# Three single PSUM banks each for maxima and scores in the attention stage, and the scan's last columns copied by VectorE

### Which function is being tuned?

```python
h = tok(x)                                  # gated 3x3 unfold mixer, 8 images of 56*56 tokens, 64 channels
h = concat([cls_tok, h], axis=1)            # 3137 tokens
h = h + mamba_both_ways(layernorm(h))       # selective scan, 16 states, 128 inner channels, 2 directions
h = h + attn_and_experts(layernorm(h))
# in the scan, per token:      h = exp(dt*A) * h + dt * B_t * u_t ;   y = sum over states of h * C_t
# in the attention (4 heads of 16, 2 key/value heads, causal):
scores = einsum('bhtd,bhsd->bhts', q, k) / sqrt(16); scores = where(causal, scores, -1e30)
att = softmax(scores); y = einsum('bhts,bhsd->bhtd', att, v)
# then top-2 of 8 experts with SiLU gates
```

### What does the change do?

In the attention `ST` becomes three single banks and `MX` three banks, still eight banks in all. Tiles and scores count through the rings; where one image follows the other, the count of the ring jumps, and `back` gives how far back the last user of the bank lies. The exponential is taken per head, over 512 columns instead of 1024, with a signal each. In the scan the copy of the last column moves from ScalarE to VectorE, where it stands between the input term and the scan of a state (two copies after a state of GpSimd's).

```diff
@@ -526,10 +526,7 @@
             return sum(m not in ON_POOL for m in range(n))
 
         def carries(b, u, n):
-
-            if u >= Q * 2 - 2:
-                return (b * (U - 2) + (U - 2)) * S
-            return b * (U - 2) * S + (u * S + n + 1)
+            return b * (U - 2) * S + u * S + n + 1
 
         wl = 0
         with nc.Block() as block:
@@ -867,18 +864,10 @@
                     act.activation(dst, dt[k][:], ACT.Exp,
                                    scale=a_neg[k][:, n:n + 1]).then_inc(dA_r, 1)
 
-                def keep_carry(w, u, n):
-                    act.wait_ge(h_r, w * S + n + 1 + H_0)
-                    act.activation(carry[u % 2][:, n:n + 1], hs[n % KB][:, N - 1:N], ACT.Copy).then_inc(car_r, 1)
-
                 def unit(b, u, first, last):
                     w, q = b * U + u, u // 2
                     for n in range(S):
                         decay(w, u, n)
-                        if n >= 4 and u < U - 2:
-                            keep_carry(w, u, n - 4)
-                        if n < 4 and 0 < u < U - 1:
-                            keep_carry(w - 1, u - 1, S - 4 + n)
                         if n == 1 and u % 2 == 0 and not (first and u <= 2):
                             act.wait_ge(o_w, b * Q + (q - 1) + O_0)
                             act.wait_ge(res_stored[q % 2], b * (Q // 2 * 32) + ((q - 2) // 2 * 32 + 32))
@@ -969,10 +958,15 @@
                         dve.wait_ge(dB_r, w * NDVE + before(n + 1) + B_0)
                         terms = (dA[n % 4][:], PB[n % 2][:, 0:N])
                     dve.wait_ge(hc_r, v + 1 - KB + HC_0)
-                    if u > 0:
-                        dve.wait_ge(car_r, (carries(b, u, n - KB) if n >= KB else carries(b, u - 1, n + S - KB)) + CAR_0)
+                    if u > 1:
+                        dve.wait_ge(car_r, carries(b, u - 2, n) + CAR_0)
                     dve.tensor_tensor_scan(hs[n % KB][:], *terms,
                                            0.0 if u < 2 else carry[k][:, n:n + 1], ALU.mult, ALU.add).then_inc(h_r, 1)
+
+                def keep_carry(w, u, n):
+                    if u < U - 2:
+                        dve.wait_ge(h_r, w * S + n + 1 + H_0)
+                        dve.tensor_copy(carry[u % 2][:, n:n + 1], hs[n % KB][:, N - 1:N]).then_inc(car_r, 1)
 
                 def gate(w, c, u):
                     dve.wait_ge(y_w, w * S + S + Y_0)
@@ -984,6 +978,12 @@
                     for n in range(S):
                         if n not in ON_POOL:
                             input_term(w, u, n)
+                            if n == 0 and u > 0:
+                                keep_carry(w - 1, u - 1, S - 1)
+                            if n > 1 and n - 1 in ON_POOL:
+                                keep_carry(w, u, n - 2)
+                            if n > 0:
+                                keep_carry(w, u, n - 1)
                         if n == LAG and not (first and u == 0):
                             if u > 0:
                                 gate(w - 1, b * Q + (u - 1) // 2, u - 1)
@@ -1101,7 +1101,15 @@
     NT = [len(t) for t in TILES]
     TOFF = [sum(NT[:j]) for j in range(NJ)]
     NTI = sum(NT)
-    assert NSI % 4 == 0 and NTI % 2 == 0
+    assert NSI % 4 == 0
+    RING = 3
+
+    def ring(par, i, n):
+        return (par * n + i) % RING
+
+    def back(par, i, n):
+        wrapped = 2 * n % RING
+        return RING if par or i >= wrapped else wrapped
 
     MTS = [n - 6 for n in NS]
 
@@ -1242,8 +1250,8 @@
         rec = sb("rec", [P, 512])
         Y = sb("Y", [P, 512])
         x2 = [sb(f"x2{k}", [P, 4, C]) for k in range(2)]
-        ST = [ctx.enter_context(nc.psum_tensor(f"at_ST{k}", [P, 2, 512], F32)) for k in range(2)]
-        MX = [ctx.enter_context(nc.psum_tensor(f"at_MX{k}", [P, 512], F32)) for k in range(2)]
+        ST = [ctx.enter_context(nc.psum_tensor(f"at_ST{k}", [P, 512], F32)) for k in range(RING)]
+        MX = [ctx.enter_context(nc.psum_tensor(f"at_MX{k}", [P, 512], F32)) for k in range(RING)]
         PO = ctx.enter_context(nc.psum_tensor("at_PO", [P, 512], F32))
         MI = ctx.enter_context(nc.psum_tensor("at_MI", [P, 512], F32))
 
@@ -1405,9 +1413,9 @@
                 def tile(gb, par, j, n):
                     i, h, c, w = TILES[j][n]
                     m = gb * NTI + (TOFF[j] + n)
-                    pe.wait_ge(mx_r, m + 1)
+                    k, d = ring(par, TOFF[j] + n, NTI), back(par, TOFF[j] + n, NTI)
+                    pe.wait_ge(mx_r, m - d + 1 + 3)
                     diag = 512 * c + w == P * (i + 1)
-                    k = (TOFF[j] + n) % 2
                     mm = pe.matmul(MX[k][:, 0:w], QS[par][0:96, h, i * P:i * P + P],
                                    KS[par][0:96, h // 2, 512 * c:512 * c + w], start=True, stop=not diag)
                     if diag:
@@ -1420,28 +1428,28 @@
                     g = b * NSI + (SOFF[j] + e)
                     if e == 0 and hh == 0:
                         pe.wait_ge(m_in, (b * NJ + (j + 1)) * 32)
-                    if hh == 0:
-                        pe.wait_ge(e_r, g + 1)
-                    k2 = (SOFF[j] + e) % 2
+                    i = 2 * (SOFF[j] + e) + hh
+                    k, d = ring(par, i, 2 * NSI), back(par, i, 2 * NSI)
+                    pe.wait_ge(e_r, 2 * g + hh - d + 1 + 4)
+                    dst_bank = ST[k]
                     h = 2 * kv + hh
                     for n, (k, off) in enumerate(blocks):
                         if off is None:
-                            dst, a, w = ST[k2][:, hh, n * P:n * P + P], 512 * j, P
+                            dst, a, w = dst_bank[:, n * P:n * P + P], 512 * j, P
                             diag, dd = k == NB - 1, n * P
                         else:
-                            dst, a, w = ST[k2][:, hh, off:512], 512 * j + off, 512 - off
+                            dst, a, w = dst_bank[:, off:512], 512 * j + off, 512 - off
                             diag, dd = k >= 4 * j, off
                         mm = pe.matmul(dst, KS[par][:, kv, k * P:k * P + P], QS[par][:, h, a:a + w],
                                        start=True, stop=not diag)
                         if diag:
-                            mm = pe.matmul(ST[k2][:, hh, dd:dd + P], identb[:], mask_k[:], start=False, stop=True)
-                    if hh == 1:
-                        mm.then_inc(st_w, 1)
+                            mm = pe.matmul(dst_bank[:, dd:dd + P], identb[:], mask_k[:], start=False, stop=True)
+                    mm.then_inc(st_w, 1)
 
                 def times_v(b, par, j, e):
 
                     s = b * NJ + j
-                    pe.wait_ge(e_r, b * NSI + (SOFF[j] + e + 2 + 2))
+                    pe.wait_ge(e_r, b * (2 * NSI) + 2 * (SOFF[j] + e + 2) + 4)
                     if e == 0:
                         pe.wait_ge(o_r, s + 1)
                     blocks = STEPS[j][e][1]
@@ -1565,14 +1573,15 @@
                     act.wait_ge(m_in, s * 32 + 32)
                     act.activation(m1[:, 0:W[t.j]], MI[0:NH, 0:W[t.j]], ACT.Copy).then_inc(mi_r, 1)
 
-                def exponential(b, j, e):
+                def exponential(b, par, j, e):
                     g = b * NSI + (SOFF[j] + e)
-                    act.wait_ge(st_w, g + 1)
                     act.wait_ge(pv_w, g + 1)
                     blocks = STEPS[j][e][1]
                     a, z = (0, P * len(blocks)) if blocks[0][1] is None else (blocks[0][1], 512)
-                    act.activation(E[(SOFF[j] + e) % 4][:, :, a:z], ST[(SOFF[j] + e) % 2][:, :, a:z], ACT.Exp,
-                                   scale=SC).then_inc(e_r, 1)
+                    for hh in range(2):
+                        act.wait_ge(st_w, 2 * g + hh + 1)
+                        act.activation(E[(SOFF[j] + e) % 4][:, hh, a:z], ST[ring(par, 2 * (SOFF[j] + e) + hh, 2 * NSI)][:, a:z], ACT.Exp,
+                                       scale=SC).then_inc(e_r, 1)
 
                 def take(b, j):
                     s = b * NJ + j
@@ -1585,7 +1594,7 @@
                     for j in range(NJ):
                         for e in range(NS[j]):
                             s = SOFF[j] + e
-                            exponential(b, j, e)
+                            exponential(b, par, j, e)
                             if e == MTS[j] + 1 and not (last and j == NJ - 1):
                                 nj = (j + 1) % NJ
                                 first_max(Task(where, b, f"MT{nj}"), b * NJ + j)
@@ -1620,7 +1629,7 @@
 
             @block.vector
             def _(dve):
-                for s_, n_ in ((n_pool, 9), (n_dve, 3), (r_pool, 3), (e_r, 2), (pv_w, 4), (mx_r, 2), (fin, 3), (o_r, 1), (y_r, 1),
+                for s_, n_ in ((n_pool, 9), (n_dve, 3), (r_pool, 3), (e_r, 4), (pv_w, 4), (mx_r, 3), (fin, 3), (o_r, 1), (y_r, 1),
                                (x2_out[0], 16), (x2_out[1], 16)):
                     dve.sem_inc(s_, n_)
                 dve.memset(raw[:], 0.0)
@@ -1678,9 +1687,9 @@
```

(4 more changed lines are left out.)

### What did one profiled run look like?

How to read it: one execution, slowest core, us unless ns; L and a number is a source line. 1 busy time by engine, 2 the same in 40 slices (tenths; PEclk the granted TensorE clock), 3 DMA queues, 4 the chain that set the end, 5 groups by cost and what they waited for, 6 DMA issues and landing times. The chain is left out here.

```text
span 7393.8 us, 108466 instructions
## 1 busy us (share of the span) xinstructions
PE 6511.3 (88%) x32797; PEld 2866.3 (39%) x32797; DVE 5640.0 (76%) x7505; ACT 4055.6 (55%) x5480; POOL 3118.5 (42%) x2209
## 2 busy tenths in 40 slices
PE   8878888888888888884898989898989998999999
PEld 3334444444444444442233333333333332333333
DVE  3339999999999999994878777777777784667676
ACT  4446666666666666661355545455555555445454
POOL 2118888888888888884101020201111100111111
PEclk9989999999999999996799999999999999999999
DMA  7515655555555556653010100001010100000000
GB/s 112 80 50 196 206 199 195 199 199 196 197 195 198 192 197 198 199 192 70 7 23 12 20 20 18 14 17 22 10 23 9 23 4 15 17 18 19 18 18 15
DMA packets 383757, 667.15 MB, mean 90 GB/s; under 512 B 251874, under 2 KB 261802, under 8 KB 382986
## 3 DMA queue, kind: packets, MB, share of 16 engines
q1 hardware_dynamic: 377162, 647.10, 29.1%
q0 software_dynamic: 3840, 12.85, 1.1%
q10 hardware_dynamic: 2176, 0.34, 0.0%
HBM read 591.41 MB, written 38.85 MB: 85 GB/s over the span
## 5 line engine op out<-in xcount | busy, mean ns | idle before, releaser
L1681 DVE TENSOR_REDUCE at_pm<-at_MX 128x1 f32<-128x512 f32 (+3 forms) x2912 | 1710.1, 625 | 458.3 <-PE at_MX L1411 342.5
L1574 ACT ACTIVATE at_E<-at_ST 128x1024 f32<-128x1024 f32 (+1 forms) x1472 | 1339.7, 923 | 1222.7 <-PE at_ST L1434 828.6
L1028 POOL TENSOR_TENSOR mb_hc<-mb_hs,mb_cs 128x785 f32<-128x785 f32 x1024 | 1746.0, 1714 | 393.2 <-DVE mb_hs L974 346.7
L735 PE MATMUL mb_PY<-mb_hc,mb_ident 128*128 128x512 f32 (+1 forms) x4096 | 1529.8, 510 | 0.0
L1411 PE MATMUL at_MX<-at_KS,at_QS 96*128 96x512 bf16 (+3 forms) x2912 | 1083.9, 376 | 195.1 <-DVE at_pm L1681 139.9
L974 DVE TENSOR_TENSOR_SCAN mb_hs<-mb_dA,mb_carry,mb_PB 128x785 f32<-128x785 f32 x576 | 1065.5, 1850 | 133.2 <-DVE mb_PB L958 97.1
L735 PEld LDWEIGHTS mb_PY<-mb_hc,mb_ident 128*128 128x128 f32 x4096 | 761.8, 197 | 630.6 <-issue 523.2
L1434 PE MATMUL at_ST<-at_QS,at_KS 98*128 98x512 bf16 (+3 forms) x3488 | 947.1, 332 | 39.7 <-DMA at_QS<-at_m 38.8
L958 DVE TENSOR_TENSOR mb_PB<-mb_du,mb_PB 128x785 f32<-128x785 f32 x768 | 738.2, 961 | 72.9 <-PE mb_PB L722 61.6
L1454 PE MATMUL at_PO<-at_E,at_V 128*32 128x512 f32 (+3 forms) x6976 | 723.2, 502 | 16.7 <-ACT at_O L1581 14.6
L1411 PEld LDWEIGHTS at_MX<-at_KS,at_QS 96*128 96x128 bf16 x2912 | 286.2, 99 | 1163.1 <-DVE at_pm L1681 979.4
(11 more groups left out here) (252 smaller groups left out, 8328.9 us busy)
## 6 DMA issues: line engine op xcount, KB each, us to landing
mb_cs<-scratch_bc_rows SPq DMA_DIRECT2D x512, 785.0 KB, 4.4
mb_bs<-scratch_bc_rows SPq DMA_DIRECT2D x256, 392.5 KB, 4.4
tok_img<-in_x_dram SPq DMA_DIRECT2D x16, 784.0 KB, 14.1
at_QS<-at_parts SPq DMA_DIRECT2D x192, 52.0 KB, 2.2
at_QS<-at_parts SPq DMA_DIRECT2D x192, 48.0 KB, 2.1
at_X<-scratch_h SPq DMA_DIRECT2D x8, 800.0 KB, 5.6
mo_x<-scratch_x SPq DMA_DIRECT2D x50, 128.0 KB, 2.4
mo_h<-scratch_h SPq DMA_DIRECT2D x50, 128.0 KB, 2.5
```

The source lines that it names most:

```text
L735: mm = pe.matmul(PY[:, lo:hi], ident[:], hc[n % KB][:, lo:hi], start=False, stop=n == S - 1, skip_group_check=True)
L1028: pool.tensor_tensor(hc[n % KB][:], hs[n % KB][:], cs[:, n % KB, :], ALU.mult).then_inc(hc_r, 1)
L1574: act.activation(E[(SOFF[j] + e) % 4][:, :, a:z], ST[(SOFF[j] + e) % 2][:, :, a:z], ACT.Exp, scale=SC).then_inc(e_r, 1)
L1681: dve.tensor_reduce(pm[:, i % 4, h, c:c + 1], MX[(TOFF[j] + n) % 2][:, 0:w], AX.X, ALU.max).then_inc(mx_r, 1)
```

### What were the times without the change?

| what | value |
|---|---|
| time, median of 3 (lowest to highest) | 7414.97 us (7412.10 to 7416.42) |
| the profiled execution's own time, its span | 7395.69 us, 7393.8 us |
| busy share of the span | PE 88%, DVE 76%, ACT 55%, POOL 42% |
| 700 to 3200 us (scan): busy of 2500 us | PE 2186, DVE 2294, ACT 1625, POOL 2153 |
| 4000 to 6000 us (attention): busy of 2000 us | PE 1791, DVE 1511, ACT 1064, POOL 273 |
| row maxima by VectorE, all | 2912, 1710.1 us busy, 458.3 us idle before them |
| exponentials of scores by ScalarE, all | 1472, 1339.7 us busy, 923 ns each |
| copies of last columns by ScalarE, in 1000 us of the scan | 266, 187 ns each |

### Did it help?

The kernel now needs 2.3% less time.

The changed kernel takes 7237.49 us (median of 4 runs, 7232.82 to 7245.78) beside 7413.53 us before (7397.04 to 7416.42 in the same comparison). The ratio is 0.9768, with a 95% interval from 0.9751 to 0.9785: 176 us faster. Of the two profiled executions, that of after has a span of 7243.9 us beside 7393.8, so the traces hold 150 us of it.

A forecast was written before the change was run, and what follows sets the result against it. No engine was taken as full in the attention; TensorE, issuing in order, waits for a free maximum bank. 7415 us less 140 gives about 7275 us, other terms cancelling or near zero; expected between 7140 and 7410 us.

The forecast's parts named there:

- main point: Attention: a third maximum bank removes about 0.19 us of TensorE waiting in each of 736 pairs, about 140 us.
- the cost of having three score banks instead of four: Attention: the fourth score of a pair must wait for the exponential of the first; taken as cancelled, so no net time.
- irregular gains: Attention: what the third maximum bank gains in irregular places, such as around the reciprocals; set equal to the three score banks' cost.
- One term of that step: Attention: four exponentials of 512 columns at 0.597 us each take 2.4 us of a pair's 3.15, so ScalarE keeps pace.
- neither a gain nor a cost: Scan: moving the column copy to VectorE brings no real gain or cost, between 30 us won and 20 us lost.
- The step that failed: Scan: the copy now stands in the pause that the scan makes anyway after its input term.

### Why was the prediction right in its main point, and what it missed?

The third maximum bank is the cause of the result. With it taken away alone, and the three single score banks kept, the attention went from 2540.6 us back to 2672.0 us, and the stretch before its first exponential from 55.4 to 70.6 us: 147 us together. About 3 us of this are TensorE's clock and not the bank: it was at the lower of its two levels for 180.9 us of the attention in the changed kernel and for 187.7 us there. The prediction said that VectorE, which takes the maxima, starves while TensorE multiplies by V and holds TensorE up right after, and that a third bank removes 0.19 us of waiting from each of 736 pairs of steps, 140 us in all. In the pair it was read from, 3.15 us became 2.85 us, more than foretold, since an earlier, smaller wait in the same pair also went (a tile that came 0.29 us after its scores now comes 0.22 us after them); averaged over all pairs it was 131.4 / 736 = 0.18 us. The mechanism and the size were right. A full pair is now bound by TensorE's own issue: no gap between scores and tiles is left.

The Trainium skill says in its page Perfetto Trace Analysis, section Matmuls, that independent groups of matmuls should rotate through different PSUM banks, so that the emptying of one overlaps the matmuls of the next. This trace agrees, with the 0.30 us of the pair beside it. It also shows that all eight banks were in use before and after, and that which work gets them decided the time.

The prediction let the cost of having three score banks instead of four cancel against irregular gains. The cost is there, and it was given back by something else than foretold. With two maximum banks, three score banks took 23.2 us more than four in the attention, of which 8.8 us (61.0 against 52.2) lie in the last image's stretch of 48 steps without tiles, where TensorE is idle 0.32 us per pair until the first bank is free. In the stretch of 48 steps of the other seven images, which is full of tiles, it was 70.42 against 69.71 us, 5 us in all. The rest is the clock's: TensorE had the lower level for 187.7 us with three banks and for 170.7 us with four, and half of the difference is 8.5 us. With that taken out, three score banks cost 14.7 us, two maximum and three score banks take as long as the attention of before (2578.1 us beside 2575.5 to 2578.4 in four executions), and two and four take 2563.4 us. So what the smaller ring costs, single banks with one exponential each gave back. The attention and the stretch before its first exponential together gained 132 us, beside the 140 us foretold.

One term of that step was mis-sized: four exponentials of 512 columns were put at 2.4 us of ScalarE per pair, from 0.597 us each, but in a row they take 2.06 us, as each starts 0.48 us after the one before. VectorE's four tiles were put at 2.7 us in the same way, and take 2.40 us in a row in the pair, before and after. Two of 1024 columns in a row took 1.98 us. So one exponential per head costs ScalarE next to nothing: with four single score banks and two maximum banks the attention took 2648.8 us beside 2657.4 us before. The Trainium skill says in Perfetto Trace Analysis, section Optimizing Scalar/DVE Operations, that the profiled latency of an instruction holds about twice the data-access overhead that keeps the engine busy, as the half that acknowledges the write overlaps with the next instruction. The trace agrees in kind, with 0.60 us shown and 0.48 us taken; the factor of two can't be read off these rows.

For the scan stage the prediction expected neither a gain nor a cost, within 30 us won and 20 us lost. It gained 18 us (2799.4 to 2781.0), inside that bound, and with the new scan alone the kernel was 19 us faster. That it fell inside is in part luck, as the reason given was wrong. The step that failed was to take the pause between input term and scan for a fixed one that the copy merely fills. Its length was set by register instructions that work out the values of the waits: two of them made it 0.28 us, one 0.19 us, none 0.09 us. With the copies and the wait for them left out altogether, the pause was 0.19 us nearly everywhere and the stage 40 us shorter. So the wait for ScalarE's copy cost an instruction of 0.09 us at each such scan, even where the copy was long done. The first of the eight images shows that it was this instruction and not the copies themselves: its code has constants in the waits and no register instruction there, the pause was 0.09 us in every kernel, and the image took 334.1 us before and 333.6 us without copies. Copies on VectorE that nobody reads, added to the kernel before, made the stage 9.5 us shorter though ScalarE kept its own.

The change still has that wait, except in unit 1 of an image's eight (a unit is 785 tokens of one direction). It gains because in states 8 to 15 of units 0 to 5 the wait for GpSimd's product has no register instruction any more: the trace shows it there as a plain wait, together with that for the input term and under it. The code gives a likely reason, which no run tests: from state 8 on that wait compares with the value that VectorE's new copy, eight states before, has already worked out for its own wait. Only a little over half of what the pauses save (30 us with the new scan, 17 with unread copies) reaches the stage. With the new scan 11 us of it are lost elsewhere on VectorE, and why is open.

The total came out at 7237 us, beside 7275 us foretold, within the range. Of the 38 us between, 18 are the scan's. The other 20 are found in no stage: the two profiled executions differ by only 150 us, and the two halves of the change, timed alone, gained 141 and 19 us. They are no more than the interval of the comparison (159 to 185 us of gain) leaves open.

### What carries over to other kernels?

When an engine that issues in order feeds two others through PSUM banks, look at the longest burst in which it feeds neither, and at who waits right after it: that consumer gets the spare bank. A split of one instruction on two banks into two on one bank each is what can free that bank, and costs little where instructions of the consumer overlap in a row; but look for stretches in which the other consumer works alone, as the shorter ring shows there.

In a loop, a wait whose value depends on the loop's counter costs a register instruction even when it is long fulfilled; in the part of this program that is written out with constants it cost nothing. On a chain of dependent instructions, count what stands between one's end and the next one's start, and put it ahead of the first.

### What did the runs show of the hardware that was not expected?

- Exponentials of 512 columns from PSUM on ScalarE have 0.60 us each in the profile, but four in a row span 2.06 us: one every 0.48 us. For 1024 columns it is 1.02 us and 1.98 us for two: one every 0.96 us.
- A register instruction on VectorE has 0.040 us in the trace, but takes 0.085 to 0.09 us of its queue. Between an input term and its scan none left 0.09 us of pause, one made 0.19 us and two made 0.28 us.
- A copy of one column on VectorE (147 ns) between the input term and the scan added nothing to the pause: it starts 0.09 us before the input term's recorded end.
- Four executions of the same attention code took 2654 to 2673 us. With half of TensorE's time at the lower clock level taken off (153.6 to 191.1 us at that level), they agree within 3 us.
